# Fused layernorm, attention and gated feed-forward: bias loads split and moved, weights stored by load, two VectorE reorderings

**Trace summary.** One profiled execution on the slowest core, in us unless ns is written; L12 is line 12 of the kernel. 1 busy time (PEld: TensorE's weight loads), 2 busy tenths in 40 slices (PEclk: granted clock), 3 DMA queues, 4 the chain that ended last, 5 costly groups with the idle time before them and its releaser, 6 DMA issues.

```text
span 79.5 us, 1387 instructions; the slowest of 8 cores (78.5 to 79.5 us)
## 1 busy us (share of the span) xinstructions
PE 72.8 (92%) x476; PEld 64.0 (81%) x476; DVE 63.9 (80%) x84; ACT 56.4 (71%) x126; POOL 58.2 (73%) x44
## 2 busy tenths in 40 slices
PE   3993599999999999999999999999899999999960
PEld 1340479999998799999998989898797989889850
DVE  1058999972769990999999999699899997699570
ACT  1614799988131299979879695999999899994100
POOL 5070096999998069999797979729689998999300
PEclk9999999999999999999999999999999999999999
DMA  0979999999999999999999300000000000000025
GB/s 0 283 129 280 340 302 305 345 342 321 337 350 366 329 333 345 338 354 341 329 224 233 122 0 0 0 0 8 0 0 0 0 0 0 0 0 0 8 85 178
DMA packets 5240, 13.77 MB, mean 173 GB/s; under 512 B 589, under 2 KB 882, under 8 KB 5106
## 3 DMA queue, kind: packets, MB, share of 16 engines
q1 hardware_dynamic: 5184, 13.63, 54.2%
q10 hardware_dynamic: 50, 0.06, 0.3%
HBM read 13.16 MB, written 0.52 MB: 172 GB/s over the span
## 4 chain that ended last, share of the span: by engine, by line
PE 58%; ACT 15%; POOL 9%; DMA 6%; issue 4%; DVE 3%; SPq 0%; ACTq 0%
PE ps_g L283 17%; PE ps_u L283 14%; PE ps_y L298 14%; ACT w_raw L394 6%; POOL gu_lo L479 6%; DMA acc<-x 6%; POOL dn_lo L484 3%; PE ps_g L244 3%; PE ps_kv L244 3%; PE ps_g L268 2%; PE ps_u L268 2%; ACT dn_hi L404 2%; ACT L419 2%; ACT L467 2%; ACT h_hi L425 1%
## 5 line engine op out<-in xcount | busy, mean ns | idle before, releaser
L479 POOL TENSOR_TENSOR gu_lo<-w_raw,gu_hi 128x1024 fp32r<-128x1024 f32 x10 | 24.6, 2460 | 2.8 <-ACT gu_hi L387 2.8
L484 POOL TENSOR_TENSOR dn_lo<-w_raw,dn_hi 128x512 fp32r<-128x512 f32 x14 | 19.2, 1372 | 5.1 <-ACT dn_hi L404 5.1
L394 ACT ACTIVATE w_raw<-w_raw,scale 128x128 f32<-128x128 f32 x48 | 15.4, 398 | 0.0
L387 ACT CAST gu_hi<-w_raw 128x1024 fp32r<-128x1024 f32 x10 | 10.4, 1045 | 3.2 <-DVE w_raw L586 3.2
L586 DVE TENSOR_TENSOR w_raw<-w_raw,ps_scale 128x1024 f32<-128x1024 f32 x10 | 12.0, 1209 | 0.0
L298 PE MATMUL ps_y<-dn_hi,h_hi 128*128 128x512 f32 x26 | 10.3, 395 | 0.0
L298 PE MATMUL ps_y<-dn_hi,h_lo 128*128 128x512 f32 x26 | 10.3, 395 | 0.0
L298 PE MATMUL ps_y<-dn_lo,h_hi 128*128 128x512 f32 x26 | 10.1, 390 | 0.0
L511 POOL TENSOR_TENSOR gu_lo<-w_raw,gu_hi 128x512 fp32r<-128x512 f32 x7 | 8.9, 1295 | 0.6 <-ACT gu_hi L381 0.6
L283 PE MATMUL ps_g<-xT_hi,gu_lo 128*128 128x256 f32 x52 | 8.7, 290 | 0.5 <-POOL gu_lo L479 0.4
L404 ACT CAST dn_hi<-w_raw 128x512 fp32r<-128x512 f32 x14 | 8.7, 622 | 0.4
(11 more groups left out here) (120 smaller groups left out, 141.2 us busy)
## 6 DMA issues: line engine op xcount, KB each, us to landing
w_raw<-w_all SPq DMA_DIRECT2D x13, 512.0 KB, 14.9
w_raw<-w_all SPq DMA_DIRECT2D x16, 256.0 KB, 14.6
wq_raw<-wq SPq DMA_DIRECT2D x1, 1024.0 KB, 13.3
acc<-x SPq DMA_DIRECT2D x2, 256.0 KB, 4.2
wkv<-wkv_all SPq DMA_DIRECT2D x1, 512.0 KB, 11.0
out<-acc SPq DMA_DIRECT2D x1, 256.0 KB, 2.1
out<-acc SPq DMA_DIRECT2D x2, 128.0 KB, 1.9
bias_raw<-biases ACTq DMA_DIRECT2D x1, 54.0 KB
```

The lines of the kernel that those rows point to most:

```text
L387: nc.scalar.copy(gu_hi[:, n % GU_RING], w_raw[:, n, GATE:UP + 1]).then_inc(gu_hi_done, 1)
L394: last = nc.scalar.mul(w, w, scale[:, n, s:s + 1])
L479: nc.gpsimd.tensor_tensor(gu_lo[:, n % GU_RING], w_raw[:, n, GATE:UP + 1], gu_hi[:, n % GU_RING].bitcast(F32), ALU.subtract).then_inc(gu_l ...
L484: nc.gpsimd.tensor_tensor(dn_lo[:, n % DN_RING], w_raw[:, n, DOWN], dn_hi[:, n % DN_RING].bitcast(F32), ALU.subtract).then_inc(dn_lo_done, 1)
```

**Starting point.**

| | us |
|---|---|
| median of 3 runs | 81.56 |
| lowest, highest | 81.14, 81.95 |
| the profiled execution's own time | 81.63 |
| its span in the profile, slowest core (5) | 79.5 |
| spans of all cores | 78.5 to 79.5 |
| busy: TensorE (matmuls) | 72.8 (92%) |
| busy: VectorE | 63.9 (80%) |
| busy: GpSimd | 58.2 (73%) |
| busy: ScalarE | 56.4 (71%) |
| DMA moved | 13.77 MB |

**Computes.**

```python
def reference(x, Wq, bq, Wk, bk, Wv, bv, w1, w1_scale, w3, w3_scale, w2, w2_scale):
    xn = layernorm(x)                                   # x: 2 x 1024 x 512
    # attention, D = 16, 32 query heads, 8 key/value heads
    q = einsum('bse,edh->bsdh', xn, Wq) + bq
    k = repeat(einsum('bse,edh->bsdh', xn, Wk) + bk, 4, axis=-1)
    v = repeat(einsum('bse,edh->bsdh', xn, Wv) + bv, 4, axis=-1)
    attn = softmax(einsum('bsdh,bseh->bsde', q, k) / sqrt(16), axis=-1)
    att = einsum('bsde,bseh->bsdh', attn, v).reshape(..., 512)
    # feed-forward, hidden size 1792 = 14 blocks of 128; per-block (de)quantized
    g = xn @ dequant(w1, w1_scale).T
    u = xn @ dequant(w3, w3_scale).T
    y = (silu(g) * u) @ dequant(w2, w2_scale).T
    return x + att + y
```

**Change tried.** The weights of gate and up of blocks 1 to 13, of gate 0, of up 0 and of all down blocks are separate arrays in DRAM, each load contiguous; before, all three matrices of a block lay interleaved by row. The bias array has 4 rows in place of 36; GpSimd clears the SBUF tile, and ScalarE's queue issues two loads of the same 4 rows, to rows 0 and 32, behind the load of the scales. In the steady loop VectorE scales the later gate/up block ahead of the step's attention piece rather than behind it; step 8 has no gate/up scaling but scales the down weights of block 8 behind its attention piece, which ScalarE did before in step 9; gate/up of blocks 11, 12 and 13 are scaled in steps 9, 10 and 11 instead of 8, 9 and 10. The semaphore `bias_cleared` is new (its declaration is left out below).

```diff
@@ -17,9 +17,10 @@
 GATE, UP, DOWN = 0, 1, 2
 
 
-def fused_block(nc: bass.Bass, x, scales, biases, wq, wkv_all, w_all, out):
+def fused_block(nc: bass.Bass, x, scales, biases, wq, wkv_all, first_gate, first_up, gu_all, dn_all, out):
     T, E = x.shape
-    NBLK, _, MATS, _ = w_all.shape
+    NBLK = dn_all.shape[0]
+    MATS = 3
     KB = E // P
     TILES = T // P
     DH = wkv_all.shape[3]
@@ -35,17 +36,18 @@
     BIAS_LO = 32
     BY_MATRIX = 4
     assert TILES == 2 and T <= BANK and DH == P and DH * REP == E == BANK and TILES * 2 * DH <= BANK
-    assert NBLK * SCALES <= BANK and NBLK == 14 and biases.shape == (BIAS_LO + REP, QKV)
+    assert NBLK * SCALES <= BANK and NBLK == 14 and biases.shape == (REP, QKV)
+
+    EXP_STEP = 8
 
 
     STEADY = 4
-    SCALE_AT = {n: [n + 3] for n in range(4, NBLK - 3)}
+    SCALE_AT = {n: [n + 3] for n in range(4, EXP_STEP)} | {n: [n + 2] for n in range(EXP_STEP + 1, NBLK - 2)}
     SPLIT_AT = {n: [n + 2] for n in range(4, NBLK - 2)}
     DN_AT = {n: [n - 1] for n in range(4, NBLK - 3)} | {NBLK - 3: [NBLK - 4, NBLK - 3], NBLK - 2: [NBLK - 2, LAST]}
-    DN_SCALED_BY_ACT = range(2, NBLK)
+    DN_SCALED_BY_DVE = [0, 1, EXP_STEP]
 
     DOWN_AT = {n: [n - 2] for n in range(2, NBLK)}
-    EXP_STEP = 8
 
 
     LN_STEPS = ["stats0", "moments0", "less_mean0", "stats1", "moments1", "half", "guess", "square", "newton", "rstd"]
...
@@ -173,15 +175,15 @@
         @block.sync
         def _(sp):
             def load_gate_up(n):
-                sp.dma_start(w_raw[:, n, GATE:UP + 1], w_all[n, :, GATE:UP + 1]).then_inc(gu_in[n], 16)
+                sp.dma_start(w_raw[:, n, GATE:UP + 1], gu_all[n - 1]).then_inc(gu_in[n], 16)
 
             def load_down(n):
-                sp.dma_start(w_raw[:, n, DOWN], w_all[n, :, DOWN]).then_inc(dn_in[n], 16)
+                sp.dma_start(w_raw[:, n, DOWN], dn_all[n]).then_inc(dn_in[n], 16)
 
             for t in range(TILES):
                 sp.dma_start(acc[:, t], x_tiles[t]).then_inc(x_in[t], 16)
-            sp.dma_start(w_raw[:, 0, GATE], w_all[0, :, GATE]).then_inc(gu_in[0], 16)
-            sp.dma_start(w_raw[:, 0, UP], w_all[0, :, UP]).then_inc(up0_in, 16)
+            sp.dma_start(w_raw[:, 0, GATE], first_gate).then_inc(gu_in[0], 16)
+            sp.dma_start(w_raw[:, 0, UP], first_up).then_inc(up0_in, 16)
             load_gate_up(1)
             load_gate_up(2)
             load_down(0)
@@ -395,10 +397,10 @@
                 last.then_inc(dn_scaled_act, 1)
 
             def down_hi(n):
-                if n in DN_SCALED_BY_ACT:
-                    act.wait_ge(dn_scaled_act, upto(DN_SCALED_BY_ACT, n))
+                if n not in DN_SCALED_BY_DVE:
+                    act.wait_ge(dn_scaled_act, n + 1 - upto(DN_SCALED_BY_DVE, n))
                 else:
-                    act.wait_ge(dn_scaled_dve, n + 1)
+                    act.wait_ge(dn_scaled_dve, upto(DN_SCALED_BY_DVE, n))
                 if n >= DN_RING:
                     act.wait_ge(y_done, n - DN_RING + 1)
                 nc.scalar.copy(dn_hi[:, n % DN_RING], w_raw[:, n, DOWN]).then_inc(dn_hi_done, 1)
@@ -424,9 +426,11 @@
                     act.wait_ge(y_done, n - H_RING + 1)
                 nc.scalar.copy(h_hi[:, n % H_RING], ps_u[:, n % 2, 0:T]).then_inc(hhi_done, 1)
 
-            act.dma_start(bias_raw[:], biases).then_inc(bias_in, 16)
             act.wait_ge(row_cleared, 1)
             act.dma_start(scale_row[0:1, :], scales).then_inc(scales_in, 16)
+            act.wait_ge(bias_cleared, 1)
+            for row in (0, BIAS_LO):
+                act.dma_start(bias_raw[row:row + REP], biases).then_inc(bias_in, 16)
             act.wait_ge(eps_set, 1)
             nc.scalar.activation(warm[:, 0:1], eps[:], ACT.Sqrt, bias=eps[:])
             centre()
@@ -466,7 +470,8 @@
                     act.wait_ge(exp_ready, 1)
                     nc.scalar.activation(scores[:], scores[:], ACT.Exp, scale=float(D) ** -0.5).then_inc(exp_done, 1)
                 for b in DN_AT.get(n, []):
-                    down_scale(b)
+                    if b not in DN_SCALED_BY_DVE:
+                        down_scale(b)
                     down_hi(b)
                 for later in SPLIT_AT.get(n, []):
                     gate_up_hi(later)
@@ -485,6 +490,7 @@
                                         ALU.subtract).then_inc(dn_lo_done, 1)
 
             nc.gpsimd.memset(scale_row[:], 0.0).then_inc(row_cleared, 1)
+            nc.gpsimd.memset(bias_raw[:], 0.0).then_inc(bias_cleared, 1)
             nc.gpsimd.memset(eps[:], EPS).then_inc(eps_set, 1)
             nc.gpsimd.memset(ones[:], 1.0).then_inc(ones_set, 1)
             pool.wait_ge(ones_set, 1)
@@ -492,7 +498,7 @@
                                     compare_op=ALU.is_equal, fill=0.0).then_inc(ident_set, 1)
             nc.gpsimd.tensor_copy(ones_r[:], ones[0:BIAS_LO + REP, :]).then_inc(ones_r_set, 1)
             pool.wait_ge(ones_r_set, 1)
-            pool.wait_ge(bias_in, 16)
+            pool.wait_ge(bias_in, 2 * 16)
             nc.gpsimd.tensor_copy(bias_parts[:], bias_raw[:]).then_inc(bias_hi_done, 1)
             pool.wait_ge(bias_hi_done, 1)
             low = bias_parts[BIAS_LO:BIAS_LO + REP]
@@ -714,10 +720,12 @@
             for n in range(STEADY, NBLK):
                 hidden_lo(n - 1)
                 hidden_product(n)
+                for later in SCALE_AT.get(n, []):
+                    scale_gate_up(later)
                 for piece in after_step.get(n, []):
                     piece()
-                for later in SCALE_AT.get(n, []):
-                    scale_gate_up(later)
+                if n == EXP_STEP:
+                    scale_down(n)
             hidden_lo(LAST)
             att_wait()
 
@@ -749,18 +757,18 @@
     x_parts = x.reshape(CORES, -1, x.shape[-1])
     w1, w3, w2 = (np.asarray(w) for w in (L0_ffn_w1, L0_ffn_w3, L0_ffn_w2))
     inter, dim = w1.shape
-    w_all = np.stack([rows_first(w1), rows_first(w3), w2.T.reshape(inter // P, P, dim)], axis=2)
+    gate_rows, up_rows = rows_first(w1), rows_first(w3)
     scales = np.concatenate([np.asarray(L0_ffn_w1_scale), np.asarray(L0_ffn_w3_scale),
                              np.asarray(L0_ffn_w2_scale).T], axis=1)
     bq, bk, bv = (np.asarray(b).reshape(-1) for b in (L0_attn_bq, L0_attn_bk, L0_attn_bv))
     kv = bk.size
-    biases = np.zeros((32 + bq.size // kv, 3 * kv), np.float32)
-    for first in (0, 32):
-        biases[first, :2 * kv] = np.concatenate([bk, bv])
-        biases[first:first + bq.size // kv, 2 * kv:] = bq.reshape(kv, -1).T
+    biases = np.zeros((bq.size // kv, 3 * kv), np.float32)
+    biases[0, :2 * kv] = np.concatenate([bk, bv])
+    biases[:, 2 * kv:] = bq.reshape(kv, -1).T
     shared = {
         "scales": scales.reshape(1, -1), "biases": biases, "wq": k_blocks(L0_attn_Wq), "wkv_all": np.stack([k_blocks(L0_attn_Wk), k_blocks(L0_attn_Wv)], axis=2),
-        "w_all": w_all,
+        "first_gate": gate_rows[0], "first_up": up_rows[0], "gu_all": np.stack([gate_rows[1:], up_rows[1:]], axis=2),
+        "dn_all": w2.T.reshape(inter // P, P, dim),
     }
     shared = {name: np.ascontiguousarray(a) for name, a in shared.items()}
     in_maps = [{"x": np.ascontiguousarray(part), **shared} for part in x_parts]
```

More of the change, by code:

```diff
@@ L142, in fused_block @@
             sem(s) for s in ("up0_in", "scales_in", "bias_in", "wkv_in", "wq_in", "stored"))
-        warm_up_set, eps_set, ones_set, row_cleared, ident_set, ln_ops, sqrt_done, centred, xn_act_done, xn_dve_done, t_done = (
-            sem(s) for s in ("warm_up_set", "eps_set", "ones_set", "row_cleared", "ident_set", "ln_ops", "sqrt_done", "centred",
+        bias_cleared, warm_up_set, eps_set, ones_set, row_cleared, ident_set, ln_ops, sqrt_done, centred, xn_act_done, xn_dve_done, t_done = (
+            sem(s) for s in ("bias_cleared", "warm_up_set", "eps_set", "ones_set", "row_cleared", "ident_set", "ln_ops", "sqrt_done", "centred",
                              "xn_act_done", "xn_dve_done", "t_done"))
```

**Forecast.** TensorE was taken to bound the middle up to step 8, then ScalarE and GpSimd, the end set by gate/up scaling, rounding and subtraction. +1.8 (likelier) or +0.85, less 0.3, gave nearly 1.4 us more: 82.9 us, range 81.4 to 83.7.

**After the run.** The edit cost 1.6% of the run time.

| | before | after |
|---|---|---|
| ratio of the times, with its 95% interval | 1 | 1.0157 (1.009 to 1.0224) |
| the times compared, us | 81.14 to 81.95 | 82.76 to 83.01 |
| spans of the cores in the profile, us | 78.5 to 79.5 | 79.9 to 80.8 (seven cores; core 3: 83.0) |

By the ratio the change costs 1.28 us (0.0157 x 81.62, the median of four runs of before), so that 82.9 us stands against 81.62. Two of the five executions after the change, the profiled one among them, took longer (84.75 and 85.02 us) with one core at a lower mean granted TensorE clock (in the profile core 3, at 0.959) and are not compared.

The account below looks back on a forecast made before the run.

Parts of the forecast that it names:

- the likelier of the two sums: Whole kernel: +1.8 us if the table load stands behind the wait, less 0.3; the other sum has +0.85, load ahead.
- the start was given -0.3: Kernel start: 54 KB of biases no longer travel ahead of x, a gain of 0.3 us.
- the 1.28 us saved on ScalarE would be eaten: Steps 8 to 9: block 11's scaling, behind block 8's hidden remainder, ends at 58.0 to 58.8; rounding began at 57.80.
- Block 12's was forecast to end at 62.2 to 63.1 us: VectorE's attention sums (2.28 us) push block 12's scaling to 62.2 to 63.1, against ScalarE's rounding at 61.12.
- TensorE would pay at the last block: ScalarE's step 11 starts 0.85 to 1.8 us later, and with it GpSimd's last remainder, for which TensorE waits.
- the table load stands behind the wait for the subtraction: Step 7 to 8: the load, begun at 49.41 before, waits for the later subtraction; likelier case, total +1.8 us.
- The slip of the exponential: Step 7 to 8: subtraction ends 1.2 us later; exponential slips about 0.8 us if the table load waits, block 10's remainder too.
- 54 KB of biases less ahead of x: Kernel start: these biases no longer travel ahead of x, on which VectorE begins at 4.57 us; worth 0.3 us.
- The strongest way to the other side: x lands 0.8 us sooner, ScalarE's 1.28 reaches GpSimd, two 0.41 us waits go: 80.3 us; faster by over 1%: 0.12.

**Why the forecast of a slower kernel held, and which steps of it missed.**

The main cause of the loss is in the loop, and it is the order of VectorE's work. The loop's change alone made the kernel 1.0113 of before (1.008 to 1.0146) and lengthened the stretch from the move of keys and values to the first output add from 44.0 to 45.0 us on every core. Two things do it together. Gate/up of blocks 11 to 13 are scaled one step later, behind the hidden remainder that itself waits for ScalarE, and ScalarE then stands 1.43 and 0.57 us waiting for those of blocks 11 and 12. And the row maximum's subtraction ends so late that the exponential waits 0.57 us. With the scalings put back a step earlier the stretch of the changed kernel fell from 45.0 to 44.1 us; with the row maximum put first alone it fell to 44.5; with both, to 43.5. So the late scaling costs 0.9 us and the late subtraction 0.55, and what is left of the loop's change, above all block 8's down weights scaled on VectorE, gives 0.5 back. The rest of the loss, about 0.5 us, lies at the start and comes from the changed loads.

- The forecast was 82.9 us, slower by 1.3 us. By the ratio 1.0157 the kernel takes 82.9 us. The direction and the place of the loss were right. The figure agrees in part by luck: the likelier of the two sums was the wrong one, and two terms missed in opposite directions (the loop was given +1.8 and lost 1.0, the start was given -0.3 and the loads cost 0.5). Its two sums come to 83.1 and 82.1 us, and 82.9 is neither of them but lies between.
- That the 1.28 us saved on ScalarE would be eaten, because block 11's scaling now stands behind block 8's hidden remainder: right. The forecast had its scaling end at 58.0 to 58.8 us; on the same core it ended at 58.21 (57.00 + 1.21), which is 58.54 on the time of the kernel before, as this core was 0.33 us ahead when it came to the loop. Block 12's was forecast to end at 62.2 to 63.1 us and ended at 62.20, or 62.53.
- That TensorE would pay at the last block, for GpSimd's remainder: right. TensorE's last wait grew from 0.32 to 0.86 us, and the last remainder began 1.0 us later (68.82 + 0.33 against 68.12). The other half of TensorE's loss lies earlier: a wait for block 7's down remainder grew from 0.16 to 0.71 us, and that one the forecast did not name.
- Whether the table load stands behind the wait for the subtraction: wrong in the likelier case. The load ran from 49.07 to 50.35 us while the subtraction was still going on until 50.89, and only the exponential waited, 0.57 us. The term was +1.8 us with the load behind the wait and +0.85 us with it ahead; the loop lost 1.0 us. The Trainium skill, page "ScalarE: Activation LUTs", section "What ACT_TABLE_LOAD costs", gives about 1,283 ns for the load itself; the trace agrees with 1.28 us.
- The slip of the exponential was forecast as 0.8 us from a subtraction that ends 1.2 us later (from its own rows, 48.87 + 1.2 - 49.41, that is 0.7). The second miss is here: the subtraction ended 2.35 us later. It took 2.63 us instead of 1.41, being issued 0.32 us after GpSimd had begun a 2.40 us remainder, and ended 0.55 us after it. With 1.41 us it would have ended at 49.67, by estimate, before the load did at 50.35, and the exponential would not have slipped; it slipped by 0.55. Put first again, the subtraction took 1.41 us and the exponential waited for nothing.
- That 54 KB of biases less ahead of x would give 0.3 us: the term had the wrong sign. x came 0.3 us sooner on the median core of the changed kernel, but not at all with the loads' change alone (4.03 us against 4.01). The biases came later as well, and GpSimd rounded them (0.50 and 0.99 us) in the middle of VectorE's layernorm. The loads' change alone cost 1.0058 of before (1.0005 to 1.0111), about 0.5 us, and moved the first gate product of the median core from 9.13 to 9.84 us. With the rounding left out it was 9.22 us in the changed kernel. How much of this belongs to the contiguous weights was not tried by itself; the stretch behind the start did not change with them, but with the rounding left out VectorE waited 0.21 to 0.57 us for the first gate matrix on three cores, which it did on no core before, and why that matrix is later stays open. The forecast's reason, that no engine waits for weights, held on the core whose rows it read and not on all: in the kernel before, VectorE waited up to 0.61 us for weights of early blocks on two cores, and after the change 0.54 us on one.
- The strongest way to the other side, the saved 1.28 us reaching GpSimd, exists: with both steps of VectorE's order undone the stretch was 43.5 us, half a microsecond under before. Of TensorE's two waits of 0.41 us it removed one, that for block 11's remainder; the other stayed at 0.42. (With both gone and x 0.8 us sooner the forecast's own terms give 79.9 us, and not its 80.3.) It needed just what the change took away, a scaling that does not stand behind a remainder which waits for ScalarE.

**What to carry to other kernels.**

When work is taken off one engine of a chain and given to another, look at what the taker now does later, and behind which wait of its own that stands: here 1.28 us came off ScalarE, and ScalarE spent 1.43 us waiting for the block that VectorE had put off. Before a small load or a short instruction on GpSimd is moved, look at what VectorE does at the new time, since the two can hold each other up for a whole instruction. And time such moves part by part: the loads cost 0.6% and the order of the loop 1.1%, while the one part that does gain could not be seen behind them.

**What the runs showed of the hardware that was not expected.**

VectorE and GpSimd stop each other, and the profile books the standstill as busy time (VectorE's busy time on one core grew by 2.6 us with only 0.68 us of new work). The subtraction of two SBUF tensors (128 x 512) took 0.69 us when it was issued in the last 0.15 us of a GpSimd remainder, 1.41 us when issued some 0.9 us before its end, and 2.63 us when issued near the start of a longer one. Whatever its duration, it ended 0.54 to 0.56 us after the remainder that was under way, on all eight cores of all eight kernels. Layernorm steps of 128 x 2 elements took up to 0.99 us in place of 0.16 while GpSimd formed the biases' remainder (0.99 us), and the two normalisations up to 1.74 us in place of 0.74. It goes the other way too: in the kernel before, GpSimd's remainder that began during the subtraction took 2.86 us on core 0, against 2.42 for the next. The core that shows 0.69 us is core 3 of the changed kernel, with a mean granted clock of 0.959, where the two engines met at another point of their work; there GpSimd's next remainder, begun 0.11 us after the subtraction, took 2.85 us (timeline, VectorE, then GpSimd):

```profile
51.20 0.69 DVE L653 TENSOR_TENSOR scores<-scores,top 128x512 f32<-128x512 f32 x1
...
50.06 1.29 POOL L489 TENSOR_TENSOR dn_lo<-w_raw,dn_hi 128x512 fp32r<-128x512 f32 x1 [0.59 <-ACT dn_hi L406]
51.31 2.85 POOL L484 TENSOR_TENSOR gu_lo<-w_raw,gu_hi 128x1024 fp32r<-128x1024 f32 x1
```

The Trainium skill, page "SBUF — State Buffer", section "Who interferes with whom", says that the two share one pair of SBUF ports, and that a VectorE instruction with two SBUF inputs contends there with a GpSimd instruction that reads SBUF. It says the same of a VectorE instruction in a mode that uses both pairs of ports, which a `tensor_scalar` can be: whoever issues first has the shared pair for the whole instruction, and the other is blocked. The traces agree with 2.63 against 0.69 us, and with the same `tensor_scalar` pair at 1.74 against 0.74 us, though they don't show its mode; VectorE's multiplications of gate/up with the scales, which read one operand from PSUM, took 1.21 to 1.22 us in the loop whatever GpSimd did.

A table load that the program doesn't write, but that stands ahead of a function of another table, ran while the instruction behind it still waited: load from 49.07 us, wait of 0.57 us, exponential at 50.92. In the kernel before nothing showed this, since the wait was already over when the load began.
